# One transformer layer on one core: modulation joined to the projections, and the mixing stage's inputs loaded and scaled during attention

## The chip, the core and the metric

The kernel runs on one core of one Trainium2 chip. The core's engines are TensorE (PE in the rows, PEld for its weight loads), VectorE (DVE), ScalarE (ACT), GpSimd (POOL) and SyncE (SP), each with its own instruction stream; they meet through semaphores. The metric is the device time of one execution in microseconds (us). The kernel before took 2074.01 us, the median of three runs (2072.56 to 2074.69).

## The reference

Two batches of 2048 tokens with 512 features go through one layer: modulation from a conditioning vector, attention with grouped keys, and a mixture of eight experts of which each token takes two.

```python
mod = (_silu(L0_c) @ L0_wmod).reshape(L0_c.shape[0], 6, 1, -1)
sa, ca, ga, sb, cb, gb = (mod[:, 0], ..., mod[:, 5])
ga = (2 * (ga >= 0) - 1) * jnp.maximum(jnp.abs(ga), 0.25)   # gb likewise
h = _layernorm(x, axis=-1) * (1 + ca) + sa
x = x + ga * _L0_attn_ref(h, Wq, Wk, Wv, Wo)   # 16 heads in 4 groups, causal, bias -slope*sqrt(i-j)
h = _layernorm(x, axis=-1) * (1 + cb) + sb
x = x + gb * _L0_ffn_ref(h, ...)               # top 2 of 8 experts, silu between w1 and w2
```

All of it is float32 from the reference's side.

## The kernel before

The kernel is a chain of stages. Each is a block with one program per engine (`nc.Block()`), and a block starts when every engine has left the one before it and the semaphores of that one are cleared.

1. `modulation`: the 6 MB of `wmod` come in four pieces; TensorE multiplies the conditioning by them into six rows; VectorE finishes the rows one by one (L196 to L215); SyncE writes the rows to DRAM and reads them back spread over 128 partitions into `rows_bc` (`spread`, L167). The weights and the first eight tiles of `x` for the next stage are requested in between (`fetch`).
2. `projections`: 32 token tiles in 8 groups of four (`SUP`). For a group VectorE takes statistics (`statistics`, L290), centres each tile and shifts it with two instructions that read `rows_bc` (`norm`, L282), TensorE turns the tile (`transposes`, L401), ScalarE copies the turned tile to `p_ht` (L341), TensorE runs six products per group (`project`, L409: four of queries, one of keys, one of values). ScalarE (L350) and VectorE (L304) split queries and keys into a high and a low part, which ScalarE's queue writes to DRAM. TensorE handles group s while the others prepare group s+1.
3. `attention`: 64 pairs of query blocks. SyncE first loads an identity, the distance table, keys and queries, then each engine runs an order written out by hand over pairs and key blocks. GpSimd spreads the reciprocals (`widen`, L582) and stores each finished pair (`store`, L591), and at the end waits until all stores have landed (L603).
4. A block of its own sets the unused part of `w2` to zero on VectorE (L1604).
5. `mix_and_gate`: SyncE loads the output weights `g_wo` twice, small constants, and per token tile the attention output `g_ot` and `x`. VectorE multiplies the weights by `ga` (L925), and TensorE's first product waits for these eight instructions (L873). Then per tile: product, residual, layer norm, turn, gate.
6. `route` sorts tokens by expert into 72 tiles of 128 slots.
7. `run_experts`: 72 tiles; for each GpSimd gathers rows, TensorE and the others compute, and GpSimd adds the result into the output by an indirect transfer (L1521), which waits for the one before it to have landed (L1519).

Of the kernel before, what the change touches and what calls it, by code (L numbers as in the profile page):

```python
# [7 lines left out]
F32 = mybir.dt.float32  # L8
# [8 lines left out]
P = 128  # L17
# [11 lines left out]
SA, CA, GA, SB, CB, GB = range(6)  # L29
# [38 lines left out]
class LayerNorm:  # L68
# [66 lines left out]
def modulation(nc, c_t, wmod, mod_dram, rows_bc, fetch, rest_in):  # L135


    with ExitStack() as ctx:
        m = Mem(nc, ctx)
        ct = m.sb("m_ct", [P, C, B])  # L140
        th = m.sb("m_th", [P, C, B])
        act_c = m.sb("m_act", [P, C, B])
        w = m.sb("m_w", [P, C, 6 * DM])
        row = m.sb("m_row", [P, 6, DM])
        mag = m.sb("m_mag", [P, 2, DM])
        sgn = m.sb("m_sgn", [P, 2, DM])
        pm = m.ps("m_pm", [P, 6, DM])
        c_in = m.sem("c_in")
        w_in = [m.sem(f"w_in{k}") for k in range(C)]
        tanh_done = m.sem("tanh_done")  # L150
        silu_step = m.sem("silu_step")
        mod_done = m.sem("mod_done")
        row_step = m.sem("row_step")
        rows_done = m.sem("rows_done")
        mod_out = m.sem("mod_out")
        bc_in = m.sem("bc_in")

        with nc.Block() as block:

            @block.sync  # L160
            def _(sp):
                sp.dma_start(ct[:], c_t.rearrange("(k p) b -> p k b", p=P)).then_inc(c_in, 16)
                for k in range(C):
                    sp.dma_start(w[:, k, :], wmod[k * P:(k + 1) * P, :]).then_inc(w_in[k], 16)
                fetch(sp)

                def spread(rows, arrived):  # L167

                    sp.wait_ge(rows_done, rows[-1] + 1)
                    for v in rows:  # L170
                        q = 32 * (v % 4)
                        sp.dma_start(mod_dram[v], row[q:q + B, v, :]).then_inc(mod_out, 16)
                    sp.wait_ge(mod_out, (rows[-1] + 1) * 16)
                    for v in rows:
                        for b in range(B):
                            sp.dma_start(rows_bc[:, b, v, :], mod_dram[v, b, :].partition_broadcast(P)).then_inc(arrived, 16)


                spread((SA, CA), bc_in)
                spread((GA, SB, CB, GB), rest_in)  # L180
                sp.wait_ge(bc_in, 2 * B * 16)

            @block.scalar
            def _(act):
                act.wait_ge(c_in, 16)
                nc.scalar.activation(th[:], ct[:], ACT.Tanh, scale=0.5).then_inc(tanh_done, 1)

            @block.vector
            def _(dve):
                dve.wait_ge(tanh_done, 1)  # L190

                nc.vector.scalar_tensor_tensor(out=act_c[:], in0=th[:], scalar=1.0, in1=ct[:],
                                               op0=ALU.add, op1=ALU.mult).then_inc(silu_step, 1)
                dve.wait_ge(silu_step, 1)
                nc.vector.tensor_scalar(act_c[:], act_c[:], 0.5, None, ALU.mult).then_inc(silu_step, 1)
                for v in range(6):  # L196
                    q = slice(32 * (v % 4), 32 * (v % 4) + B)
                    dve.wait_ge(mod_done, v + 1)
                    if v in (SA, SB):
                        nc.vector.tensor_copy(row[q, v, :], pm[q, v, :]).then_inc(rows_done, 1)  # L200
                    elif v in (CA, CB):
                        nc.vector.tensor_scalar(row[q, v, :], pm[q, v, :], 1.0, None, ALU.add).then_inc(rows_done, 1)
                    else:

                        k = v // 3
                        nc.vector.tensor_scalar(sgn[q, k, :], pm[q, v, :], 0.0, 2.0,
                                                ALU.is_ge, ALU.mult).then_inc(row_step, 1)
                        dve.wait_ge(row_step, 3 * k + 1)
                        nc.vector.scalar_tensor_tensor(out=mag[q, k, :], in0=sgn[q, k, :], scalar=-1.0,
                                                       in1=pm[q, v, :], op0=ALU.add, op1=ALU.mult).then_inc(row_step, 1)  # L210
                        dve.wait_ge(row_step, 3 * k + 2)
                        nc.vector.tensor_scalar(mag[q, k, :], mag[q, k, :], 0.25, None, ALU.max).then_inc(row_step, 1)
                        dve.wait_ge(row_step, 3 * k + 3)
                        nc.vector.scalar_tensor_tensor(out=row[q, v, :], in0=sgn[q, k, :], scalar=-1.0,
                                                       in1=mag[q, k, :], op0=ALU.add, op1=ALU.mult).then_inc(rows_done, 1)  # L215

            @block.tensor
            def _(pe):
                pe.wait_ge(silu_step, 2)
                for k in range(C):  # L220
                    pe.wait_ge(w_in[k], 16)
                    for v in range(6):
                        q = 32 * (v % 4)
                        last = nc.tensor.matmul(pm[q:q + B, v, :], act_c[:, k, :], w[:, k, v * DM:(v + 1) * DM],
                                                start=(k == 0), stop=(k == C - 1), tile_position=(0, q))
                        if k == C - 1:
                            last.then_inc(mod_done, 1)


RX_P = 8  # L230


def projections(nc, x, xt, x_in, wq, wk, wv, idn, q_scale, weights_in, rest_in, rows_bc, v_all, q_dram, k_dram):

    RX, RH, RT, RO, RS = RX_P, 4, 2, 4, 2
    BODY = 2 * SUP  # L240
    ITEMS = G + 2
    PAIRS = G + 1
    with ExitStack() as ctx:
        m = Mem(nc, ctx)
        ln = LayerNorm(m, "p", SUP)
        hn = m.sb("p_hn", [P, RH, DM])
        ht = m.sb("p_ht", [P, 2, C, WIDE])
        hi = m.sb("p_hi", [P, RS, WIDE], F32R)
        lo = m.sb("p_lo", [P, RS, WIDE], F32R)
        tp = [m.ps(f"p_tp{k}", [P, C, P]) for k in range(RT)]  # L250
        po = [m.ps(f"p_po{k}", [P, WIDE]) for k in range(RO)]

        norm_done = m.sem("norm_done")
# [9 lines left out]
        with nc.Block() as block:  # L263

            @block.sync
            def _(sp):

                sp.wait_ge(rest_in, 4 * B * 16)

                with sp.Fori(1, NT // BODY) as n:  # L270
                    for l in range(BODY):

                        sp.wait_ge(norm_done, n * BODY + l + 1)
                        sp.dma_start(xt[:, l % RX, :], x[bass.ds(n * (BODY * P) + l * P, P), :])\
                          .then_inc(x_in[l % RX], 16)

            @block.vector
            def _(dve):
                dve.sem_inc(norm_done, RX)
                dve.sem_inc(lo_done, PAIRS)  # L280
# [9 lines left out]
                def statistics(n, u):  # L290

                    for j in range(SUP):
                        l = u * SUP + j
                        dve.wait_ge(x_in[l % RX], (n + 1) * 16)
                        ln.statistics(nc, xt[:, l % RX, :], j)
                    ln.deviation(nc, dve, n * 2 + u)

                def split(n, u, item):

                    slot = (u * PAIRS + item) % RS  # L300
                    bank = (u * ITEMS + item) % RO

                    dve.wait_ge(hi_done, n * (2 * PAIRS) + u * PAIRS + item + 1)
# [5 lines left out]
                def body(n, more):  # L309
                    for u in range(2):  # L310
                        ahead = u == 0 or more
                        after = (n, 1) if u == 0 else (n + 1, 0)
                        if ahead:
                            statistics(*after)
# [6 lines left out]
                for j in range(SUP):  # L321
                    norm(0, j)
# [1334 lines left out]
```

## Time and profile before

| | us |
|---|---|
| median of three runs | 2074.01 |
| the profiled execution | 2075.65 |
| its span, first to last instruction | 2073.9 |
| TensorE busy | 1895.8 |
| VectorE busy | 1510.5 |
| ScalarE busy | 1219.2 |
| GpSimd busy | 301.5 |

The profile is of one execution. A busy time says how long an engine had an instruction in it; whether that time matters depends on whether the others wait for it just there. The times in the rows count from the span's start. "Idle before" in brackets tells how long an engine stood still before a row and what released it.

### The profile page before, as it was taken

The numbers are of one execution on the slowest core, as the hardware profiler recorded it, in microseconds if no ns is written. First come the engines' busy times: TensorE is split into PE (matmuls) and PEld (weight loads), VectorE is DVE, ScalarE is ACT, GpSimd is POOL, SyncE is SP. The second block draws the span as 40 slices with busy tenths as digits, with TensorE's granted clock in tenths as the row PEclk, the third lists the DMA queues.
The fourth block names the chain that finished last, engine by engine and source line by source line (L and its number), as shares of the span: only waits on it lengthen the run. The fifth ranks groups of instructions, "written<-read, shape, count | busy, mean of one in ns | idle before, by whom it ended". The sixth has DMA issues, their size and how long they took to land. (4 is left out here: it accounts for less than half of the span.)

```text
span 2073.9 us, 49163 instructions
## 1 busy us (share of the span) xinstructions
PE 1895.8 (91%) x17520; PEld 1366.2 (66%) x17521; DVE 1510.5 (73%) x3313; ACT 1219.2 (59%) x2287; POOL 301.5 (15%) x340
## 2 busy tenths in 40 slices
PE   2999699999999999999999999959884599999996
PEld 0555378888888888888888888835453355555553
DVE  3555188888888888888888888837775566666665
ACT  0222189999999999999999999901112422222221
POOL 0000000001010000000000000000000145444553
PEclk7999889999999999999999999979985699999998
DMA  7443512121121121211211211045767155555554
GB/s 274 144 151 132 157 31 68 32 53 48 50 52 51 30 71 30 71 30 50 50 50 31 69 40 40 9 162 180 225 200 236 36 93 92 94 92 91 92 94 61
DMA packets 119231, 184.64 MB, mean 89 GB/s; under 512 B 19469, under 2 KB 70669, under 8 KB 116249
## 3 DMA queue, kind: packets, MB, share of 16 engines
q1 hardware_dynamic: 78072, 97.48, 16.9%
q0 software_dynamic: 20224, 46.74, 11.9%
q10 hardware_dynamic: 20736, 37.76, 5.1%
q8 instruction: 126, 2.06, 0.4%
q14 instruction: 73, 0.59, 0.1%
HBM read 116.63 MB, written 65.30 MB: 88 GB/s over the span
## 5 line engine op out<-in xcount | busy, mean ns | idle before, releaser
L747 PE MATMUL a_t<-a_idn,a_xs 128*128 128x128 f32 x4352 | 630.6, 277 | 3.9 <-ACT a_pt L686 2.0
L670 ACT ACTIVATE a_xs<-a_xs,a_mn 128x1664 f32<-128x1664 f32 (+15 forms) x512 | 613.4, 1199 | 25.5 <-DVE a_mn L621 22.1
L621 DVE CUSTOM_DVE_ANT_0 a_xs<-a_s,a_dist 128x1024 f32<-128x1024 f32 (+7 forms) x512 | 497.7, 982 | 118.2 <-PE a_s L722 115.7
L747 PEld LDWEIGHTS a_t<-a_idn,a_xs 128*128 128x128 f32 x4352 | 494.9, 141 | 108.9 <-issue 49.0
L722 PE MATMUL a_s<-a_kp,a_qp 128*128 128x512 f32 (+3 forms) x1280 | 448.3, 416 | 23.8 <-DMA a_qp<-q_dram 18.2
L686 ACT ACTIVATE a_pt<-a_t 128x512 f32<-128x512 f32 x704 | 409.0, 595 | 83.9 <-PE a_t L747 78.8
L631 DVE COPY a_pt<-a_t 128x512 f32<-128x512 f32 x384 | 264.1, 688 | 58.1 <-PE a_t L747 56.0
L759 PE MATMUL a_o<-a_pt,v_all 128*32 128x128 f32 x8704 | 290.9, 275 | 0.0
L759 PEld LDWEIGHTS a_o<-a_pt,v_all 128*32 128x32 f32 x8704 | 221.9, 109 | 61.7 <-issue 47.0
L722 PEld LDWEIGHTS a_s<-a_kp,a_qp 128*128 128x128 f32 x1280 | 205.5, 193 | 42.6 <-DVE a_mn L621 21.5
L621 DVE CUSTOM_DVE_ANT_0 a_xs<-a_s,a_dist,a_mn 128x1024 f32<-128x1024 f32 (+7 forms) x256 | 206.9, 808 | 1.1 <-PE a_s L722 1.0
L587 POOL COPY a_recw<-a_rec 128x256 f32<-128x256 f32 x64 | 25.6, 401 | 1248.3 <-DVE a_rec L637 1248.3
L1387 PE MATMUL e_py<-w,e_hzt 128*128 x432 | 197.2, 592 | 0.7 <-ACT e_hzt L1425 0.7
L1369 PE MATMUL e_pz<-w,e_xtt 128*128 x576 | 183.1, 461 | 0.0
L1432 ACT ACTIVATE e_th<-e_z 128x352 f32<-128x352 f32 x72 | 35.7, 496 | 205.6 <-DVE e_z L1465 205.6
L881 PE MATMUL g_pp<-g_wo,g_ot 128*128 (+1 forms) x256 | 121.4, 623 | 32.5 <-DVE g_wo L925 23.6
L1521 POOL DMA_INDIRECT out<-e_ys,slot_row x72 | 115.1, 1598 | 203.8 <-DMA out<-e_ys,slot_row 184.9
L1387 PEld LDWEIGHTS e_py<-w,e_hzt 128*128 128x128 f32 x432 | 82.0, 190 | 84.8 <-issue 69.8
L1512 POOL DMA_INDIRECT e_xt<-h_dram,slot_token x72 | 92.0, 1278 | 297.1 <-PEq L1346 275.4
L1369 PEld LDWEIGHTS e_pz<-w,e_xtt 128*128 128x128 f32 x576 | 104.4, 191 | 46.0 <-issue 0.5
L422 PE MATMUL p_po<-p_ht,p_wq 128*128 128x512 f32 x256 | 117.6, 605 | 0.8 <-ACT p_ht L341 0.8
L1483 DVE SCALAR_TENSOR_TENSOR e_part<-e_yb,e_xt,rows_bc 128x512 f32<-128x512 f32 x144 | 102.0, 749 | 16.2 <-DVE e_yb L1477 16.2
(142 smaller groups left out, 1556.9 us busy)
## 6 DMA issues: line engine op xcount, KB each, us to landing
a_qp<-q_dram SPq DMA_DIRECT2D x256, 128.0 KB, 3.2
p_xt<-x SPq DMA_DIRECT2D x32, 256.0 KB, 3.2
q_dram<-p_hi ACTq DMA_DIRECT2D x32, 256.0 KB, 2.5
q_dram<-p_lo ACTq DMA_DIRECT2D x32, 256.0 KB, 2.8
a_kp<-k_dram SPq DMA_DIRECT2D x32, 256.0 KB, 5.9
o_dram<-a_os POOLq DMA_DIRECT2D x128, 64.0 KB, 1.8
g_ot<-o_dram SPq DMA_DIRECT2D x32, 256.0 KB, 3.5
g_xt<-x SPq DMA_DIRECT2D x32, 256.0 KB, 2.8
```

The costliest lines, as they stand in the source:

```text
L422: last = nc.tensor.matmul(po[bank][:], w, ht[:, u, c, :], start=(c == 0), stop=(c == C - 1))
L621: nc.vector.tensor_tensor_reduce(out=xs[:, n % XR, r, row:row + b - a], in0=sp_ps[hs % 2][:, 0:b - a], in1=dst[:, off + a:off + b], scale= ...
L631: nc.vector.tensor_copy(pt[:, s % PR, :], bank(n, b)[:]).then_inc(copied["D"], 1)
L670: nc.scalar.activation(xs[:, n % XR, r, a:b], xs[:, n % XR, r, a:b], ACT.Exp, scale=-1.0, bias=mn[:, n % XR, r, 1 + small:2 + small], accu ...
L686: nc.scalar.activation(pt[:, s % PR, :], bank(n, b)[:], ACT.Copy).then_inc(copied["A"], 1)
L722: last = nc.tensor.matmul(sp_ps[hs % 2][:, c - a:e - a], qp[:, pair.load % 2, r, h // 2, qb % 2 * P:(qb % 2 + 1) * P], kp[:, pair.u % 2, c ...
L747: last = nc.tensor.transpose(bank(n, b)[:, r * P:(r + 1) * P], xs[:, n % XR, r, b * P:(b + 1) * P], idn[:])
L759: last = nc.tensor.matmul(op[r * D:(r + 1) * D, small, :], v_all[:, pair.batch * NB + c, pair.group * D:(pair.group + 1) * D], pt[:, s % P ...
L881: last = nc.tensor.matmul(pp[l % RP][:], ot[:, l % RO, g, :], w, start=(g == 0), stop=(g == G - 1))
L1369: last = nc.tensor.matmul(pz[l % 2][:, 0:HF], xtt[:, l % 2, c, :], w1[:, c, bass.ds(e * HF, HF)], start=(c == 0), stop=(c == C - 1))
L1387: last = nc.tensor.matmul(py[l % 2][:], hzt[:, l % 2, c * P:(c + 1) * P], w2[:, c, bass.ds(e * DM, DM)], start=(c == 0), stop=(c == len(HC ...
L1521: pool.indirect_dma_start(out, bass.IndirectOffsetOnAxis(ap=slot_row[:, k:k + 1], axis=0), ys[:, k % RY, :], None, bounds_check=(NT + 1) * ...
```

## The change

- Modulation and projections become one block, `project_inputs`, written out without loops. SyncE asks for four tiles of `x` first, then for the columns of `wmod` that hold SA and CA, then for the projection weights, and last for the other two thirds of `wmod`.
- SA and CA are no longer spread over partitions: the two rows are copied to SBUF, turned on TensorE into columns (`first_rows`, `columns`), and ScalarE applies them while it copies the turned tile: four instructions of 128x128 with scale and bias in place of one of 128x512. VectorE's two instructions per tile become one (`whiten`).
- The other four rows are computed after group 0 (`side_rows` on TensorE, `other_rows` on VectorE); GpSimd's queue spreads them.
- Attention's constants, first keys and first queries are requested by SyncE inside the projections (`prefetch`), after the q and k of the first batch have landed.
- The mixing stage's weights and constants are loaded during attention, after the first unit's queries. GpSimd multiplies the weights by `ga` after its `widen(8)`. Eight tiles of `g_ot` are loaded at the end of SyncE's attention program. GpSimd no longer waits at the end of attention for its stores; SyncE waits for them before it loads the second batch.
- The block that only sets `w2` to zero is gone; GpSimd does it at the start of mixing.
- The experts handle 71 tiles, in the last round 11 in place of 12.

```diff
-    def norm(n, l):
-        dve.wait_ge(tp_done, n * BODY + l + 1)
-        ln.centre(nc, hn[:, l % RH, :], xt[:, l % RX, :], l % SUP, row_of(rows_bc, n, CA)).then_inc(norm_done, 1)
-        dve.wait_ge(norm_done, RX + n * BODY + l + 1)
-        ln.shift(nc, hn[:, l % RH, :], l % SUP, row_of(rows_bc, n, SA)).then_inc(h_done, 1)
+    def norm(k):
+        if k >= RH:
+            dve.wait_ge(tp_done, k - RH + 1)
+        ln.whiten(nc, hn[:, k % RH, :], xt[:, k % RX, :], k % SUP).then_inc(h_done, 1)
+    def whiten(self, nc, out, src, j):
+        return nc.vector.tensor_scalar(out, src, self.mean[:, j, 0:1], self.rstd[:, j:j + 1], ALU.subtract, ALU.mult)
...
+    def columns():
+        for v in range(2):
+            dve.wait_ge(first_done, v + 1)
+            nc.vector.tensor_copy(first[0:B, v, :], pm[v][0:B, :]).then_inc(first_copied, 1)
+        dve.wait_ge(turned, 1)
...
-    nc.scalar.activation(ht[:, u, :, j * P:(j + 1) * P], tp[l % RT][:], ACT.Copy).then_inc(ht_done, 1)
+    for c in range(C):
+        last = nc.scalar.activation(ht[:, s % 2, c, j * P:(j + 1) * P], tp[k % RT][:, c, :], ACT.Identity,
+                                    scale=cols[:, CA, c, b:b + 1], bias=cols[:, SA, c, b:b + 1])
...
+    for k in range(RX, NT):
+        load(k)
+        if k == NT - SUP:
+            for slot in range(RS):
+                sp.wait_ge(stage_out[slot], LOADS // B * PAIRS // RS * 32)
+            prefetch(sp)
...
+    for s in range(LOADS):            # VectorE
+        if s + 1 < LOADS:
+            statistics(s + 1)
...
+        if s == 0:
+            other_rows()
...
+    def scale(self, nc, pool, rows_bc):
+        pool.wait_ge(self.wo_in, B * 16)
+        for b in range(B):
+            for g in range(G):
+                nc.gpsimd.tensor_tensor(self.wo[:, b * G + g, :], self.wo[:, b * G + g, :], rows_bc[:, b, GA, :],
+                                        ALU.mult).then_inc(self.wo_scaled, 1)
...
                     if n:
                         store(n - 1)
+                    if n == PAIRS_U:
+                        mixer.scale(nc, pool, rows_bc)
                 store(PAIRS - 1)
-                for k in range(2):
-                    pool.wait_ge(o_out[k], PAIRS // 2 * 32)
...
+                for l in range(RX):
+                    sp.dma_start(xt[:, l, :], x[l * P:(l + 1) * P, :]).then_inc(x_in[l], 16)
+                fetch(sp, 0)
...
-                for k in range(ST):
-                    if k + LEAD < ST:
+                for k in range(TILES):
+                    if k + LEAD < TILES:
```

TensorE at the start, before: the six modulation rows into `m_pm`, then, in the next block, the turns of the first four tiles, then the products of group 0.

```order
L217 UNCONDITIONAL_BRANCH
L224 MATMUL m_pm<-m_w,m_act 2x512 x24
L158 UNCONDITIONAL_BRANCH
L395 UNCONDITIONAL_BRANCH
L406 MATMUL p_tp<-p_idn,p_hn 128x128 x16
```

TensorE at the start, in the change, up to the first products of group 0 and 1; `m_first` holds the two rows that are turned, `g_ot` is the buffer that now also serves as `p_ht`.

```order
L369 UNCONDITIONAL_BRANCH
L376 MATMUL p_tp<-p_idn,p_hn 128x128 x8
L384 MATMUL m_pm<-m_w,m_act 2x512 x8
L391 MATMUL m_pm<-p_idn,m_first 128x2 x8
L376 MATMUL p_tp<-p_idn,p_hn 128x128 x8
L416 MATMUL p_po<-g_ot,p_wq 128x512 x4
...
L420 MATMUL p_po<-p_wv,g_ot 128x128 x16
L400 MATMUL m_pm<-m_w,m_act 2x512 x16
L416 MATMUL p_po<-g_ot,p_wq 128x512 x4
```

Of 24 modulation products 8 stay ahead of group 0, and 16 now stand between the values of group 0 and the first product of group 1.

VectorE between group 0 and group 1, before: the last split of a group (`p_lo`) and behind it at once the statistics for the group to come.

```order
L304 SCALAR_TENSOR_TENSOR p_lo<-p_po,p_hi 128x512
L294 ISA
L89 BN_STATS p_stats<-p_xt 128x6 x4
L94 ISA
L97 BN_AGGR p_mean<-p_stats 128x2 x4
```

VectorE at the same place in the change; the four rows L281 to L289 stand a second time behind L278, and then come the statistics, the eight short rows to `p_rstd`, and the first `whiten` of tile 8.

```order
L296 SCALAR_TENSOR_TENSOR p_lo<-p_po,p_hi 128x512
L281 TENSOR_SCALAR m_sgn<-m_pm 2x512
L284 SCALAR_TENSOR_TENSOR m_mag<-m_sgn,m_pm 2x512
L287 TENSOR_SCALAR m_mag<-m_mag 2x512
L289 SCALAR_TENSOR_TENSOR m_row<-m_sgn,m_mag 2x512
L276 COPY m_row<-m_pm 2x512
L278 TENSOR_SCALAR m_row<-m_pm 2x512
...
L90 BN_STATS p_stats<-g_wo 128x6 x4
```

The ten row instructions, and the wait for TensorE's 16 products ahead of them, now stand in front of the statistics of group 2.

SyncE around the joint of projections and attention, before: constants, keys and queries follow the branch into the attention block (L552).

```order
L263 UNCONDITIONAL_BRANCH
L552 UNCONDITIONAL_BRANCH
L554 DMA a_idn<-ident 128x128
L555 DMA a_dist<-dist 128x2048
L562 DMA a_kp<-k_dram 32x2048 x4
```

SyncE there in the change; L620 is the branch into attention.

```order
L209 DMA g_wo<-x 128x512 x21
L498 DMA a_idn<-ident 128x128
L499 DMA a_dist<-dist 128x2048
L504 DMA a_kp<-k_dram 32x2048 x4
L511 DMA a_qp<-q_dram 32x4x256 x8
L209 DMA g_wo<-x 128x512 x3
L202 UNCONDITIONAL_BRANCH
L620 UNCONDITIONAL_BRANCH
L511 DMA a_qp<-q_dram 32x4x256 x24
L542 DMA g_wo<-wo_t 128x4x512 x2
```

The four loads that attention's first product needs stand ahead of the last three tiles of `x`, two branches earlier than before; the output weights stand behind the first unit's queries.

## Rows read from the trace of the kernel before

**Rows 1.** Windows: each engine's busy time, granted clock, DMA share, three stages.
```profile
101.40:195.40 94.00, 90.89 (x355) 50.65 (x354) 52.81 (x109) 26.15 (x44) 0.00 (x0) 1.00 0.45 145
...
280.00:600.00 320.00, 318.57 (x4279) 265.36 (x4278) 277.00 (x606) 295.47 (x531) 27.12 (x55) 1.00 0.19 48
...
1632.00:2074.00 442.00, 416.34 (x1512) 241.67 (x1512) 278.00 (x437) 110.00 (x217) 207.07 (x144) 0.97 0.50 87
```

**Rows 2.** Timeline of the start (start, duration, engine and line, idle before).
```profile
8.25 6.43 PE L224 MATMUL m_pm<-m_w,m_act 128*2 128x512 f32 x24 [8.25 <-DMA m_w<-wmod]
...
9.06 0.13 PEld L224 LDWEIGHTS m_pm<-m_w,m_act 128*2 128x2 f32 x2 [0.70 <-issue]
9.91 0.13 PEld L224 LDWEIGHTS m_pm<-m_w,m_act 128*2 128x2 f32 x2 [0.72 <-issue]
...
19.17 1.89 PE L224 MATMUL m_pm<-m_w,m_act 128*2 128x512 f32 x12 [1.77 <-DMA m_w<-wmod]
...
52.46 6.54 PE L422 MATMUL p_po<-p_ht,p_wq 128*128 128x512 f32 x8 [0.78 <-ACT p_ht L341]
```

**Rows 3.** Windows: the granted clock (third from the end) as group 0 starts.
```profile
54.00:56.00 2.00, 2.00 (x3) 0.66 (x2) 1.26 (x6) 0.00 (x0) 0.00 (x0) 0.50 0.02 4
```

**Rows 4.** Timeline: VectorE's modulation rows, GA's first and GB's last.
```profile
21.65 0.69 DVE L206 TENSOR_SCALAR m_sgn<-m_pm 2x512 f32<-2x512 f32 x1
...
23.09 0.42 DVE L212 TENSOR_SCALAR m_mag<-m_mag 2x512 f32<-2x512 f32 x1
...
27.58 0.68 DVE L214 SCALAR_TENSOR_TENSOR m_row<-m_sgn,m_mag 2x512 f32<-2x512 f32 x1
```

**Rows 5.** Timeline: from one group's values to the next group's first turn.
```profile
82.31 0.66 PE L406 MATMUL p_tp<-p_idn,p_hn 128*128 128x128 f32 x4 [0.81 <-DVE p_hn L126]
...
193.26 2.46 DVE L89 BATCH_NORM_STATS2 p_stats<-p_xt 128x6 f32<-128x512 f32 x4
...
195.40 3.60 PE L422 MATMUL p_po<-p_ht,p_wq 128*128 128x512 f32 x8
...
197.73 0.75 DVE L121 SCALAR_TENSOR_TENSOR p_hn<-p_xt,p_mean,rows_bc 128x512 f32<-128x512 f32 x1
...
199.33 0.66 PE L406 MATMUL p_tp<-p_idn,p_hn 128*128 128x128 f32 x4 [0.33 <-DVE p_hn L126]
```

**Rows 6.** Timeline: ScalarE through one product and one turned tile.
```profile
203.46 0.69 ACT L350 ACTIVATE p_hi<-p_po,p_q_scale 128x512 fp32r<-128x512 f32 x1 [1.33 <-PE p_po L422]
...
205.88 0.60 ACT L341 ACTIVATE p_ht<-p_tp 128x512 f32<-128x512 f32 x1 [1.74 <-DVE p_lo L304]
...
207.33 0.69 ACT L350 ACTIVATE p_hi<-p_po,p_q_scale 128x512 fp32r<-128x512 f32 x1 [0.85 <-PE p_po L422]
```

**Rows 7.** Lines: ScalarE's 128x128 with a bias column; GpSimd's copy (count, busy, mean ns).
```profile
L587 POOL COPY a_recw<-a_rec 128x256 f32<-128x256 f32 x64 | 25.6, 401 | 1248.3 <-DVE a_rec L637 1248.3
...
L1164 ACT ACTIVATE r_signs<-r_picked,r_between 128x128 f32<-128x128 f32 x72 | 25.5, 371 | 32.0 <-PE r_picked L1144 32.0
```

**Rows 8.** Timeline: the joint of projections and attention.
```profile
241.85 1.28 ACT L670 ACT_TABLE_LOAD   x1 [1.87 <-PEq L65]
...
257.52 2.04 PE L722 MATMUL a_s<-a_kp,a_qp 128*128 128x512 f32 x4 [18.18 <-DMA a_qp<-q_dram]
```

**Rows 9.** Timeline: the joint of attention and mixing.
```profile
1358.15 1.06 POOL L595 DMA_DIRECT2D o_dram<-a_os  x2 [9.38 <-DVE a_os L644]
1363.80 3.47 DVE L1604 MEMSET w<- 32x4096 f32 x1 [5.94 <-PEq L65]
...
1380.88 26.81 PE L881 MATMUL g_pp<-g_wo,g_ot 128*128 128x512 f32 x56 [23.57 <-DVE g_wo L925]
```

**Rows 10.** DMA issues of the page: size, median us from issue to landing.
```profile
o_dram<-a_os POOLq DMA_DIRECT2D x128, 64.0 KB, 1.8
```

**Rows 11.** Line L1521, GpSimd's indirect adds, with first and last start.
```profile
L1521 POOL DMA_INDIRECT out<-e_ys,slot_row x72: 1547/1586/1932, 1655.7 to 2065.6; - x72
...
  DMA out<-e_ys,slot_row: 184.9, 69
```

More of the change, by code:

```diff
@@ L155, in modulation @@
         mod_out = m.sem("mod_out")
[L156 to L227, printed above, removed]
@@ L230 @@
[L230 to L253, printed above, removed]
+        rest_in = m.sem("rest_in")
@@ L266, in _, with load @@
             def _(sp):
[L268 to L275, printed above, removed]
+                def load(k):
+                    if k >= RX:
+                        sp.wait_ge(h_done, k - RX + 1)
+                    sp.dma_start(xt[:, k % RX, :], x[k * P:(k + 1) * P, :]).then_inc(x_in[k % RX], 16)
@@ L290, in statistics @@
-                def statistics(n, u):
-                    for j in range(SUP):
[L293 to L303, printed above, removed]
+                dve.wait_ge(tanh_done, 1)
@@ L307, in split @@
                                                    op1=ALU.subtract).then_inc(lo_done, 1)
[L309 to L314, printed above, removed]
-                        for item in range(PAIRS):
-                            if ahead and item < SUP:
-                                norm(after[0], after[1] * SUP + item)
-                            split(n, u, item)
@@ new lines, in _ @@
+                ln.root(nc, act, 0)
+                act.wait_ge(weights_in, 4 * 16)
+                act.wait_ge(cols_done, 2)
+                for j in range(SUP):
+                    transposed(j)
+                for s in range(LOADS):
+                    if s + 1 < LOADS:
+                        ln.root(nc, act, s + 1)
+                    for item in range(PAIRS):
+                        high(s, item)
+                        if s + 1 < LOADS and item < SUP:
+                            transposed((s + 1) * SUP + item)
+                    values(s)
@@ L492, in attention @@
+def attention(nc, keys, mixer, constants, rows_bc, q_dram, k_dram, o_dram, v_all):
     pairs = [Pair(n) for n in range(PAIRS)]
@@ L865, in _ @@
                     fetch(sp, n)
+            @block.gpsimd
+            def _(pool):
+                nc.gpsimd.memset(w2[HC[-1][1]:P, len(HC) - 1, :], 0.0).then_inc(zero_set, 1)
             @block.tensor
@@ L1493, in body @@
                 def body(n, more, first):
-                    for l in range(BODY):
-                        if l < BODY - 1 or more:
+                    count = BODY if more else REST
+                    for l in range(count):
+                        if l < count - 1 or more:
                             hidden(*ahead(n, l, 1))
@@ new lines, in build, with constants, prefetch @@
+        rows_bc = m.sb("rows_bc", [P, B, 4, DM])
+        mixer = Mixer(m, ctx)
+        def constants(sp):
+            mixer.constants(sp, wo_t, gate_w_t, gate_b, gate_bias, ident)
+        with ExitStack() as inner:
+            v_all = inner.enter_context(nc.sbuf_tensor("v_all", [P, NT, P], F32))
+            keys = Keys(m, inner)
+            def prefetch(sp):
+                keys.constants(sp, ident, dist)
+                keys.load_keys(sp, k_dram, 0)
+                keys.load_queries(sp, q_dram, 0)
+            project_inputs(nc, x, c_t, wmod, mod_dram, wq_t, wk_t, wv_t, ident, q_scales, rows_bc, v_all, q_dram, k_dram,
+                           mixer, prefetch)
+            attention(nc, keys, mixer, constants, rows_bc, q_dram, k_dram, o_dram, v_all)
```

483 lines of the change are left out of this document (286 added, 197 removed).

## The prediction

> **What bounds the kernel now.** I read the windows by stage first, to see which engine sets the pace in each, and then the timeline at the joints between stages, where nobody does. In the projections TensorE is busy 90.9 of 94 us, in attention 318.6 of 320 us at full clock; in the experts TensorE looks full too (416 of 442 us), but its matmuls are only queued there [rows 1]. What ends last in the experts is GpSimd's indirect add: before 69 of 72 adds it sat waiting for the add before to land [rows 11]. So inside projections and attention only TensorE's instructions count, in the experts the number of tiles, and elsewhere the time that TensorE stands still. The reader is to see three large stops: TensorE's first projection product comes at 52.46 us [rows 2]; attention's block opens at 241.85 but its first product is at 257.52 [rows 8]; and between attention's last store at 1358.15 and mixing's first product at 1380.88 lie 22.7 us [rows 9]. The change works on these stops and on the number of tiles, not on the pace inside the stages.
>
> **The change part by part.** *The start.* Before, all of wmod goes first: the first quarter is used at 8.25 and the last at 19.17, so three quarters (4.72 MB) take 10.9 us, 432 GB/s [rows 2]. In the change 1.05 MB of x, 0.07 MB of identity and 2.10 MB of wmod come first, 3.2 MB: the last piece at 8.25 + (3.2-1.57)/0.432 = 12.0 us. Statistics can start with the x tiles, whose last lands near 6.6; from the statistics to the first centring is 4.47 us [rows 5], so tiles 0 and 1 are normed by about 10 and, at 0.66 a turn or twice that at the lower clock [rows 5], turned by 12. Then eight matmuls for SA and CA: a pair of passes took 0.85 us (from 9.06 to 9.91 [rows 2]) at the lower clock, half at the upper. Group 0 before was still at 0.50, the 1.2 GHz level, 1.5 us after its start [rows 3], and its first eight passes took 6.54 us against 3.60 later [rows 2, 5]. I take four to five at 0.85 and the rest at 0.43: done at 17.5 (16 if all are fast, 19 if all are slow). Two copies of 0.69, eight tiny turns (1 us), two column instructions: 20.6. Then ScalarE copies four turned tiles, four instructions of 0.25 to 0.37 each [rows 7], 1.1 us a tile, 4.6 us in all. First product: 25.2 in place of 52.46, **-27.3** (bounds -24 to -29). The projection weights (4.8 MB in by 15.7 us) lie beside this.
>
> *What is put behind group 0.* The 16 other modulation products stand in TensorE's queue after group 0. Six took 1.89 us [rows 2]; four rounds over four column groups are between 1.7 and 5.0, I take 2.0. Behind them VectorE does the ten row instructions, which before ran from 21.65 to 28.26, 6.6 us [rows 4], and only then the statistics of group 2 (4.47 [rows 5]) and the first whiten (0.42, as the row with one SBUF source [rows 4], or 0.75 at most [rows 5]). So the first turn of group 2 is ready 11.7 us after TensorE left the 16 products. TensorE has one product of 3.60 to do meanwhile and stands 8.1 us. Queued behind that turn are all other products of group 1. This stop replaces one of 0.81 [rows 5]. After it TensorE begins at the lower clock again, as after the stop at the start: 6.54 - 3.60 = 2.9 us. Together 2.0 + 8.1 + 2.9 - 0.8 = **+12.2** (bounds +7, if the clock holds and the rows are quicker, to +16).
>
> *The later groups.* TensorE waits 0.81 for the shifted tile in the looped groups and 0.33 in the last that has a successor [rows 5]. With one instruction in place of two, and no loop registers, the tile is ready at 193.26 + 4.47 + 0.42 = 198.2, before the product that began at 195.40 ends at 199.0. Four waits of 0.81 and one of 0.33 go: **-3.6** (bounds 0 to -4). ScalarE covers the price: from one split to the turned tile is 2.42 us (203.46 to 205.88), the copy was 0.60 and 0.85 was left over of 3.87 [rows 6]. Four instructions at 0.37 make the copy 1.5 at most, 0.9 more, in four of six products of a group; the other two have no copy, so the cover holds, barely. If it is gone, see the first rival.
>
> *Attention's joint.* The block opens 1.87 us after the last engine left [rows 8]. What TensorE waited for was the load of queries; constants, keys and queries are now asked for three groups earlier. Next late is only ScalarE's table load of 1.28, behind TensorE's and VectorE's first pieces. 257.52 - 241.9 = **-15.6** (bounds -13, if a remnant is late, to -18, if TensorE also keeps its clock). The loads themselves move into group 4 or 5, where the DMA engines are 0.45 busy [rows 1]; a write delayed there by a few us meets two stage buffers, 7.7 us of cover.
>
> *Inside attention.* GpSimd multiplies eight times 128x512. It has no such row; a copy of 128x256 takes 0.401 [rows 7], so 0.8 each if only size counts, and 1.6 if two inputs double it: 6 to 13 us, between widen(8) and widen(9), a pair apart (from 257.52 to 1358.15 over 64 pairs, 17.2 us [rows 8, 9]). Nothing waits for it: 0 (bounds 0 and +6). The Trainium skill ("GPSIMD Engine Reference", 3.1 Elementwise) gives 4497 ns for a two-input add of 2048 elements; an estimate from it is 1.12 us here, 9 us in all, inside the two bounds, and no run here shows it. The Trainium skill ("SBUF — State Buffer", SBUF: two separate sides) says that VectorE and GpSimd share one pair of ports and that the later one is blocked for a whole instruction, if VectorE reads two SBUF inputs or uses both ports. By that rule attention's VectorE instructions, which read one operand from PSUM, would pass; the rival below takes the other case.
>
> *Mixing's joint.* Before, GpSimd's last store is issued by 1359.21 and lands in a median of 1.8 us [rows 10]; the memset block begins at 1363.80, then loads, eight scalings, and the first product at 1380.88 [rows 9]. In the change all inputs of the first product are there. From issue to the next block: 4.6 less the landing, 2.8, so 1362.0; **-18.9** (bounds -17, if the first x tiles hold the residuals, to -22). They are asked for at the block's start and the first product takes some 6 us at the lower clock, so they are hidden. The memset on GpSimd stands before nothing.
>
> *Experts.* 71 intervals between 1655.7 and 2065.6 make 5.77 us [rows 11]; one tile less, **-5.8**.
>
> Sum against the profiled execution of 2075.65: -27.3 + 12.2 - 3.6 - 15.6 - 18.9 - 5.8 = -59.0, 2016.6. The median of the runs is 1.6 below the profiled one, so **2015 us**.
>
> **Rivals.** *ScalarE becomes the bound of the projections.* If each of the four new copies costs as much as the old one of four times the size, 0.60, a product with a tile needs 2.42 + 2.4 = 4.8 us against TensorE's 3.87. Four of them, keys, values and root make about 23.5 us, and the late split pushes the statistics; about 2 us in each of 7 groups: 2029. Against it: 0.371 in the row for 128x128 [rows 7]. *The pieces of wmod don't land in order*, but share the engines with everything behind them: then SA and CA are ready with the whole of the 9 MB, near 26, and the first product comes near 37: 2027. Against it: the quarters before were used one after the other. *The clock stays up* at both later joints, since TensorE now stands 3 us there and not 18 or 23: 2.9 each: 2009. For it only that the stops are shorter; no row here shows a stop of that length between two busy stages. *VectorE is held by GpSimd's eight multiplications*: at most 8 x 1.6 x its 0.87 busy share [rows 1], 11 us, so up to 2026; against it that they are short beside the pair. *Slower than before*: the multiplications are so slow that widen(9) comes late, and TensorE, which needs it six key blocks after VectorE made the reciprocals, stops in pair 9. The cover is a pair and six of its 17 blocks, 23 us; each multiplication above that costs its time eight times over. To eat 59 us as well, each would have to take (23 + 59)/8 = 10.3 us, 13 times what the copy's row gives for that size [rows 7]; from there on the change loses, and at 14 us each the time would be 2015 + 112 - 23 = 2104. *The change doesn't do what it says* at a joint, for instance attention still waits for its queries: 2031.
>
> **How the numbers follow.** Forecast 0.60; clock up 0.17; ScalarE 0.06; pieces out of order 0.06; VectorE held 0.05; a joint that stays 0.03; slower 0.02; the rest 0.01. The forecast's own terms, taken with their bounds, reach from 2005 to 2026; with the clock case below and the three dearer ones above, 2003 to 2029 leaves out less than 2 in 10. All cases but the slower one end at least 1% below 2074; the measurement tells 0.2% from no change, so faster 0.96, same 0.02, slower 0.02.
>
> **What would show it.** In the new profile: first projection product at 25; TensorE idle about 8 us once, in group 1, released by the normed tile; no such wait in later groups; the groups 22.7 us apart; attention's first product within 1 us of the block's opening; mixing's first product 3 us after the last store was issued; 71 indirect adds at 5.8 us. The prediction fails if attention or mixing last more than 5 us longer from their own first product, or if ScalarE is what TensorE's products wait for in the projections.

## The result, and the profile after

The changed kernel takes 2027.31 us, the median of 4 runs (2024.96 to 2032.80), against 2074.35 (2072.56 to 2076.88) for the kernel before on the same chip: ratio 0.9776, 95% interval 0.9754 to 0.9799. The forecast was 2015, range 2003 to 2029. The profiled execution took 2024.96 with a span of 2022.9, so 50.7 us less than the profiled one of before, where the working gave 59.0.

The account by stretches, each cut at the same instructions in both traces; the change is after minus before, in us:

| Stretch | Before | After | Change | Forecast |
|---|---|---|---|---|
| start to first projection product | 52.46 | 28.32 | -24.1 | -27.3 |
| from there to the projections' last product | 186.9 | 201.2 | +14.3 | +8.6 |
| TensorE idle at attention's joint | 18.18 | 2.43 | -15.8 | -15.6 |
| attention's first product to mixing's first product | 1123.4 | 1104.7 | -18.7 | -18.9 |
| from there to the first expert addition | 274.8 | 277.4 | +2.6 | 0 |
| first expert addition to the end | 418.2 | 408.8 | -9.4 | -5.8 |
| sum | | | -51.1 | -59.0 |

The start, in the timeline of the kernel after (start, duration, engine and line, idle before), against [rows 2]:
```profile
11.04 1.94 PE L376 MATMUL p_tp<-p_idn,p_hn 128*128 128x128 f32 x8 [11.04 <-DVE p_hn L127]
12.91 7.79 PE L384 MATMUL m_pm<-m_w,m_act 128*2 128x512 f32 x16
21.47 0.65 PE L391 MATMUL m_pm<-p_idn,m_first 2*128 2x2 f32 x8 [0.77 <-DVE m_first L265]
...
22.49 5.68 ACT L327 ACTIVATE g_ot<-p_tp,m_cols 128x128 f32<-128x128 f32 x16 [13.19 <-DVE m_cols L269]
...
28.32 5.27 PE L416 MATMUL p_po<-g_ot,p_wq 128*128 128x512 f32 x8 [1.70 <-ACT g_ot L327]
```
The two rows of the modulation are eight products, which stand in the trace as 16 passes, and take 7.79 us; ScalarE's 16 copies take 5.68. TensorE loads weights (PEld) for each pass, so the loads tell the pace; first after, then before:
```profile
13.71 0.13 PEld L384 LDWEIGHTS m_pm<-m_w,m_act 128*2 128x2 f32 x1 [0.72 <-issue]
14.53 0.09 PEld L384 LDWEIGHTS m_pm<-m_w,m_act 128*2 128x2 f32 x1 [0.69 <-issue]
14.96 0.09 PEld L384 LDWEIGHTS m_pm<-m_w,m_act 128*2 128x2 f32 x1 [0.34 <-issue]
```
```profile
15.94 0.09 PEld L224 LDWEIGHTS m_pm<-m_w,m_act 128*2 128x2 f32 x2 [0.33 <-issue]
16.37 0.09 PEld L224 LDWEIGHTS m_pm<-m_w,m_act 128*2 128x2 f32 x2 [0.34 <-issue]
```
After, one load comes every 0.43 us from 14.53 to the end, and only the first ones are 0.82 apart. Before, at the same pace of 0.43, two loads come at a time. The granted clock (third from the end) reads 1.00, the 2.4 GHz level, over the whole stretch:
```profile
13.00:18.00 5.00, 5.00 (x11) 1.00 1.09 355
18.00:20.60 2.60, 2.60 (x7) 1.00 1.08 422
```
In the trace of before it reads 1.00 as well, where the steps are 0.85 [rows 2]:
```profile
8.00:12.00 4.00, 3.75 (x16) 0.51 (x20) 0.00 (x0) 0.00 (x0) 0.00 (x0) 1.00 0.99 421
```
So this column doesn't show why the first steps take twice as long, in either kernel.

Behind group 0 and into group 1, TensorE's timeline:
```profile
52.58 3.61 PE L400 MATMUL m_pm<-m_w,m_act 128*2 128x512 f32 x32
56.12 3.70 PE L416 MATMUL p_po<-g_ot,p_wq 128*128 128x512 f32 x8
68.01 1.11 PE L376 MATMUL p_tp<-p_idn,p_hn 128*128 128x128 f32 x4 [8.18 <-DVE p_hn L127]
68.92 5.38 PE L416 MATMUL p_po<-g_ot,p_wq 128*128 128x512 f32 x8
```
The 16 other modulation products, 32 passes, take 3.61: 0.11 a pass, where a pass of the start takes 0.43. The stop of 8.18 stands where it was forecast (8.1). The product behind it takes 5.38 where one at the upper clock takes 3.60.

Then two first turns, of groups 2 and 4, without a wait (before, such a turn waited 0.3 to 0.8 in every one of these groups [rows 5]):
```profile
92.76 0.60 PE L376 MATMUL p_tp<-p_idn,p_hn 128*128 128x128 f32 x4
...
137.75 0.60 PE L376 MATMUL p_tp<-p_idn,p_hn 128*128 128x128 f32 x4
```
They lie two groups apart, 22.50 us each; before it was (199.33 - 82.31)/5 = 23.40 [rows 5].

What no term of the prediction holds comes in group 4. SyncE, ScalarE and TensorE from 137 to 168 us:
```profile
138.09 0.43 SPq L499 DMA_DIRECT2D a_dist<-dist  x1
138.56 2.85 SPq L504 DMA_DIRECT2D a_kp<-k_dram  x4
...
139.90 1.50 ACTq L345 DMA_DIRECT2D q_dram<-p_lo  x1
...
141.46 5.00 SPq L511 DMA_DIRECT2D a_qp<-q_dram  x8
...
151.19 0.69 ACT L338 ACTIVATE p_hi<-p_po,p_q_scale 128x512 fp32r<-128x512 f32 x1 [4.28 <-DMA q_dram<-p_lo]
...
153.17 0.66 PE L376 MATMUL p_tp<-p_idn,p_hn 128*128 128x128 f32 x4 [3.64 <-DVE p_hn L127]
...
160.72 0.60 ACT L338 ACTIVATE p_hi<-p_po 128x512 fp32r<-128x512 f32 x1 [1.80 <-DMA q_dram<-p_lo]
...
167.03 0.66 PE L376 MATMUL p_tp<-p_idn,p_hn 128*128 128x128 f32 x4 [1.07 <-DVE p_hn L127]
```
SyncE asks for some 3 MB (distances, keys, queries) within 9 us. The low part whose issue began at 139.90 has not landed when ScalarE needs its stage buffer; ScalarE waits until 151.19, so the split and the next whitening are late, and TensorE stops. The DMA issues of 137 to 172 us (size, median us from issue to landing) show why:
```profile
q_dram<-p_hi ACTq DMA_DIRECT2D x5, 256.0 KB, 5.3
q_dram<-p_lo ACTq DMA_DIRECT2D x5, 256.0 KB, 7.5
```
Between 90 and 132 us the same writes landed in 2.7 and 4.0.

The two later joints, POOL's and TensorE's timeline, against [rows 8, 9], and the granted clock behind each (third from the end):
```profile
231.98 1.21 PE L782 MATMUL a_s<-a_kp,a_qp 128*128 128x512 f32 x4 [2.43 <-PEq L66]
...
1332.16 1.07 POOL L655 DMA_DIRECT2D o_dram<-a_os  x2 [9.38 <-DVE a_os L704]
1335.93 3.51 POOL L914 MEMSET w<- 32x4096 f32 x1 [2.71 <-POOLq L66]
1336.68 8.59 PE L930 MATMUL g_pp<-g_wo,g_ot 128*128 128x512 f32 x13 [5.37 <-DVEq L967]
```
```profile
234.00:240.00 6.00, 5.26 (x9) 2.45 (x10) 5.21 (x11) 3.71 (x3) 0.00 (x0) 0.50 0.67 130
...
1337.00:1341.00 4.00, 4.00 (x5) 1.51 (x5) 0.00 (x0) 1.09 (x1) 2.44 (x1) 0.50 0.90 280
```
Attention's first product now waits for the block's opening alone, and mixing's comes 4.5 us after the start of the last stores, before 22.7. Stops of 2.4 and 5.4 us were still followed by the lower level, 0.50.

GpSimd's multiplications in attention, and the experts' additions, by line, the latter against [rows 11]:
```profile
L552 POOL TENSOR_TENSOR g_wo<-g_wo,rows_bc x8: 1264/1277/1287, 392.7 to 401.4; 128x512 f32<-128x512 f32 x8
```
```profile
L1570 POOL DMA_INDIRECT out<-g_wo,slot_row x71: 1552/1594/1758, 1614.1 to 2014.8; - x71
```
A multiplication takes 1.277 us, between the bounds of 0.8 and 1.6. The additions lie (2014.8 - 1614.1)/70 = 5.72 us apart.

### The profile page after: what moved, and what is told of

Its sections match the earlier page's. It is cut to its first block and busy times, and to the rows that moved or that the text cites. A ratio compares the mean times of both kernels' runs of the same rounds, so it can differ in the third digit from the quotient of the medians.

```text
span 2022.9 us, 48500 instructions
## 1 busy us (share of the span) xinstructions
PE 1892.9 (94%) x17507; PEld 1368.3 (68%) x17508; DVE 1468.4 (73%) x3267; ACT 1244.5 (62%) x2380; POOL 306.3 (15%) x360
## 5 line engine op out<-in xcount | busy, mean ns | idle before, releaser
L1570 POOL DMA_INDIRECT out<-g_wo,slot_row x71 | 113.3, 1595 | 211.6 <-DMA out<-g_wo,slot_row 168.8
L1561 POOL DMA_INDIRECT e_xt<-h_dram,slot_token x71 | 78.4, 1104 | 273.7 <-issue 273.7
L416 PE MATMUL p_po<-g_ot,p_wq 128*128 128x512 f32 x256 | 118.2, 608 | 1.7 <-ACT g_ot L327 1.7
L1531 DVE SCALAR_TENSOR_TENSOR e_part<-e_yb,e_xt,rows_bc 128x512 f32<-128x512 f32 x142 | 100.5, 749 | 15.6 <-DVE e_yb L1525 15.6
```

What stands on the lines that cost most here:

```text
L416: last = nc.tensor.matmul(po[bank][:], w, ht[:, s % 2, c, :], start=(c == 0), stop=(c == C - 1))
L1570: pool.indirect_dma_start(out, bass.IndirectOffsetOnAxis(ap=slot_row[:, k:k + 1], axis=0), ys[:, k % RY, :], None, bounds_check=(NT + 1) * ...
```

## The experiments

Four things were open: what the unforeseen stop costs and whether the early loads cause it; whether the rows in one piece are the stop at 68; what the start's 3.1 us are worth; and whether the terms of mixing and of the experts are what they were taken for. All kernels are edits of the changed kernel, and the code shown of them is shortened. Beside e1 to e4 the kernel before took 2072.73 us and not 2074.35, so differences of their medians to the changed kernel's 2027.31 hold some 1.6 us of that; the ratios don't.

**e1: the early loads back at attention's start.**
```
-    if k == NT - SUP:
-        for slot in range(RS):
-            sp.wait_ge(stage_out[slot], LOADS // B * PAIRS // RS * 32)
-        prefetch(sp)
 # attention, SyncE:
+    keys.prefetch(sp)
     for u in range(UNITS):
```


> Undone: the prefetch of attention's first block (identity, distances, first keys and queries, some 3 MB), issued again at attention's start. Theory (the prefetch beside the q writes makes them land late and so stops TensorE in groups 4 and 5): ScalarE's 4.28 us wait for the DMA at its fifth group's p_hi and TensorE's 3.64 us for p_hn are gone, every group from the second on takes 22.5 us, the writes land in under 4 us; attention's joint grows by about 15.6 us. Sum about -6.8 + 15.6 = +8.8 us over the 2027.3 of the changed kernel, so 2036. Rival (the writes of that stretch are late by themselves): both waits stay, and only the joint is added, 2043. Second rival (the joint was short of DMA no more): under 2027.

Measured 2035.92 us (4 runs), ratio to before 0.9817 (0.9801 to 0.9834), 8.6 above the changed kernel (8.5 by the ratios). TensorE has no idle time over 0.6 us from 70 us to the joint, and there it waits:
```profile
242.04 2.05 PE L779 MATMUL a_s<-a_kp,a_qp 128*128 128x512 f32 x4 [17.97 <-DMA a_qp<-q_dram]
```
The writes of 137 to 172 us land in 2.4 and 2.9 (median). The first theory holds: the loads made the stop. Loading early is worth 15.5 at the joint and costs 6 to 7 in groups 4 and 5.

**e2: the same loads spread over groups 2, 5 and 6.**
```
 for k in range(RX, NT):
     load(k)
+    if NT - 12 <= k < NT - 8:      # distances, a quarter each
+        sp.dma_start(keys.dst[:, part], dist[:, part])...
+for s in range(4):
+    sp.wait_ge(h_done, NT - RX + 1 + s);  keys.load_key_part(sp, k_dram, s)
+for s in range(4):
+    sp.wait_ge(h_done, NT - SUP + 1 + s); keys.load_query_part(sp, q_dram, s)
```


> The same 3 MB, spread: the distances in four pieces behind the tile loads of group 2, the first keys one piece behind each whitened tile of group 5, the first queries two pieces behind each of group 6. Theory (it is the bunching of loads on the 16 DMA engines that holds the writes back past the two stage buffers): no wait of ScalarE for the DMA over 1 us in groups 4 to 6, groups of 22.5 us, attention's first product 6.8 us earlier, 2020.5 us. Rival (the same bytes cost the same wherever they run beside writes): the stop is shared out over more places, 2027. Second rival (the last queries come too late for attention): the joint idles more than the 2.4 us of now and the sum is over 2022.

Measured 2016.99 (4 runs), ratio 0.9736 (0.9718 to 0.9753). From the first projection product to attention's first product it takes 225.26 - 28.46 = 196.8 where the changed kernel takes 203.7: 6.9 us, as the theory has it. The medians are 10.3 apart, 8.3 by the ratios; the profiled spans are 7.1 apart. What is left over is not in the traces. TensorE's stretch in which the stop was, and the writes of 137 to 172 us:
```profile
149.50 0.60 PE L385 MATMUL p_tp<-p_idn,p_hn 128*128 128x128 f32 x4
149.94 3.60 PE L425 MATMUL p_po<-g_ot,p_wk 128*128 128x512 f32 x8
153.37 3.73 PE L429 MATMUL p_po<-p_wv,g_ot 128*128 128x128 f32 x32
```
```profile
q_dram<-p_lo ACTq DMA_DIRECT2D x7, 256.0 KB, 4.0
```
It was when the bytes moved, not how many. This edit moves the loads apart and also into later groups; which of the two frees the writes was not tried. The Trainium skill ("DMA: Bandwidth & Descriptors", Queues, rings and completion order) says that each DMA engine goes round between the queues that have work for it, a packet at a time. With it agrees that ScalarE's writes were slowed (4.0 to 7.5 us) and not stopped while SyncE's queue was full.

**e3: the four other rows, one behind each low part of group 1.**
```
 split(s, item)
-    if s == 0:
-        other_rows()
+        if s == 1 and item < SIDE:
+            other_rows([(SB, GA, GB, CB)[item]])
```


> VectorE's 10 instructions for the four other rows of the modulation, 6.6 us, stand no longer in one piece ahead of group 2's statistics, but one row behind each of the first four low parts of group 1. Theory (the piece is the stop: it delays the statistics, so the whitening, so the transposes): TensorE's idle 8.2 us at 68.0 is gone and the product behind it takes 3.6 us and not 5.4: -10 us, 2017. Rival (VectorE has no room between the low parts of group 1, 2.7 us each, beside the whitening): the wait is shared out, at most -4 us, 2023. Second rival (the clock falls at another place instead): -8 us, 2019.

Measured 2017.61 (4 runs), ratio 0.9737 (0.9721 to 0.9753), 9.7 below the changed kernel (8.1 by the ratios; in the traces, from the first projection product to attention's, 225.32 - 29.16 = 196.2 for 203.7). TensorE's timeline through group 1:
```profile
57.35 3.70 PE L416 MATMUL p_po<-g_ot,p_wq 128*128 128x512 f32 x8
60.88 0.60 PE L376 MATMUL p_tp<-p_idn,p_hn 128*128 128x128 f32 x4
...
69.40 0.66 PE L376 MATMUL p_tp<-p_idn,p_hn 128*128 128x128 f32 x4 [0.61 <-DVE p_hn L127]
69.90 3.60 PE L416 MATMUL p_po<-g_ot,p_wq 128*128 128x512 f32 x8
```
The stop is down to 0.61 and the product behind it is at 3.60: the theory. The stop in group 4 is there as before (4.33 us), so the two have separate causes.

**e4: VectorE takes two of the first four tiles' copies.**
```
 # ScalarE
-for j in range(SUP):
+for j in range(0, SUP, 2):
     transposed(j)
 # VectorE, behind columns()
+for k in range(1, SUP, 2):
+    for c in range(C):
+        nc.vector.tensor_scalar(ht[:, 0, c, ...], tp[k % RT][:, c, :], cols[:, CA, c, 0:1], cols[:, SA, c, 0:1], ALU.mult, ALU.add)
```


> In the first group alone VectorE takes tiles 1 and 3 of the modulated copies out of PSUM, beside ScalarE with tiles 0 and 2 (all later groups as they were). Theory (the 16 copies of 128x128 in a row, 5.7 us, set the first product): the first product at about 25.8 instead of 28.3, -2.5 us, 2024.8. Rival (the last weights or the transposes of tiles 2 and 3 set it): under 1 us, 2026.5 or more.

Measured 2026.68 (4 runs), ratio 0.9782 (0.9766 to 0.9798): no gain that shows. The first product came at 27.18, 1.1 us earlier, but group 1's first turn, six us later, began at 33.26 where it had been 33.43. The time is the one that the rival gave, but not for its reason: VectorE's last copy still released the first product. The copies did go faster (4.2 us instead of 5.7); the first product's own eight passes then took 6.25 instead of 5.27, at the lower clock. Counted from the turned rows, 0.6 us is left at group 1's first turn (33.26 - 21.89 for 33.43 - 21.47).

**e5: the three together.** Its edit is those of e2, e3 and e4.

> The three edits together: the prefetch spread, the other rows one behind each low part of group 1, VectorE beside ScalarE in the first group. Theory (two stops, each with its own cause, and a start that the clock gives back): both stops gone, no idle time of TensorE over 1.5 us between 35 us and attention's joint, attention's first product at about 232 - 6.7 - 6.7 = 218.6, and 2007 us. Rival (the stops share a cause, the writes' way to memory, so that the gains overlap): 2012 or more.

Measured 2010.70 (2010.24 to 2011.40, 4 runs), ratio 0.9693 (0.9677 to 0.9709). Attention's first product is at 217.31, 14.7 before that of the changed kernel, and no idle time of TensorE over 1.1 us is left in the groups. The gains add up there. The total is 3.7 above what was expected, which had been added up from the differences of medians, 10.3 and 9.7; the 8.3 and 8.1 that the ratios give make 16.4, and e5 is 16.3 below the changed kernel, run again beside it (e8).

**e6: 72 expert tiles.**
```
-TILES = ROUTES // P + E - 1
-LAST = TILES // BODY
+TILES = ROUTES // P + E
+LAST = (TILES - 1) // BODY
```


> The changed kernel with 72 expert tiles, as before; the last tile holds no token here. Theory (every tile costs the period of the scattered additions, whatever it holds): 72 additions 5.74 us apart, +5.8 us, 2033. Rival (the stage gained 9.4 us from the tile that went, as the two spans by themselves read): +9.4, 2036.7. Second rival (the last tile overlapped with the end): under +2, 2029.

Measured 2032.49 (4 runs), ratio 0.9794 (0.9778 to 0.9811); the changed kernel, run again beside it (e8), 2027.02: +5.5. All four runs (2029.64 to 2034.89) lie between the two rivals' times, 2029 and 2036.7. The theory holds: a tile costs its period.

**e7: GpSimd's scaling moved into the mixing stage.**
```
-    if n == PAIRS_U:
-        mixer.scale(nc, pool, rows_bc)
 # mixing, GpSimd:
+    mixer.scale(nc, pool, rows_bc)
+    pool.wait_ge(gbs_done, 1)
     nc.gpsimd.memset(...)
```


> The eight multiplications that scale the output weights stand at the start of the mixing stage on GpSimd again, ahead of the memset; the weights and first tiles are still loaded during attention. Theory (the early scaling is what took most of the joint away): attention as long as now, eight times 1.28 us between GpSimd's last store and the first product of mixing, so about 10 us more there, 2037. Rival (the stage's opening and the loads of tiles hide it): under +5, 2032. Second rival (the multiplications slowed attention when they stood in it): attention's length falls by a microsecond or more, and the sum is under +9.

Measured 2034.66 (4 runs), ratio 0.9807 (0.9791 to 0.9824), 7.6 above e8. GpSimd and TensorE at the joint:
```profile
1335.75 1.07 POOL L655 DMA_DIRECT2D o_dram<-a_os  x2 [9.39 <-DVE a_os L702]
1339.63 9.80 POOL L552 TENSOR_TENSOR g_wo<-g_wo,rows_bc 128x512 f32<-128x512 f32 x8 [2.82 <-POOLq L66]
...
1349.54 2.90 PE L930 MATMUL g_pp<-g_wo,g_ot 128*128 128x512 f32 x3 [14.63 <-POOL g_wo L552]
```
From the last pair of stores to the first product it is 13.8 instead of 4.5: left at the joint, GpSimd's scaling would have cost 9.3 us. That isn't the scaling's share of the 18.7 gained, since before VectorE did it there, in half the time and behind a load:
```profile
1375.88 4.90 DVE L925 TENSOR_TENSOR g_wo<-g_wo,rows_bc 128x512 f32<-128x512 f32 x8 [8.61 <-DMA g_wo<-wo_t]
```
So some 4.9 is the scaling; the other 13.8 is the wait for the stores, the block that set `w2` to zero and the loads, and none of these was tried alone. From attention's first product to those last stores it is 1100.5 here, 1100.2 with the multiplications inside: they cost attention nothing. The Trainium skill ("SBUF — State Buffer", SBUF: two separate sides) has VectorE and GpSimd block each other only in certain cases, such as a VectorE instruction with two SBUF inputs. In this case eight multiplications of 1.277 us inside attention brought no loss, so no blocking that counts shows.

**e8: the changed kernel again.**

> The changed kernel as it is, for the comparison with the others on one chip: 2027, with TensorE's stops of 8.2 us at 68 and of 3 to 4.5 us at 145 to 155 both there.

Measured 2027.02 (4 runs), ratio 0.9772 (0.9756 to 0.9788), with both stops (8.18 and 5.66 us, the second longer than expected). Here the first addition comes 274.9 us after mixing's first product, and from there it is 411.4 to the end.

**e9: e5 with products for nobody in the gaps of the start.**
```
 last.then_inc(turned, 1)
+filler(3)      # matmul(pm[1], idn, wm[:, 0, 0:DM]), read by nobody
 ...
     transposes(k)
+filler(2)
```


> All three edits as before, and five products whose results nobody reads (128x512 each) on TensorE in the gaps of the start: three behind the turned rows, two behind the transposes of tiles 2 and 3. Theory (in the run of the three edits TensorE idled 2.0 and 1.6 us there, the granted clock fell to 0.5 until about 32 us, and this took back what VectorE's copies had given): the clock stays at 1.00 from 22 to 34 us, the first product of group 0 is where it was, 27.2, but group 1's first transposes come at about 32 instead of 33.3, -1.3 to -2.5 us, 2008.5. Rival (the clock of that stretch does not follow what TensorE does just before): clock at 0.5 from 26 to 31 us all the same, 2010.7 or, with the products in the way, 2011.5.

Measured 2008.97 (2006.80 to 2009.78, 4 runs), ratio 0.9685 (0.9667 to 0.9704). The windows from 26 to 32 us (PE's busy time first, granted clock third from the end), first of e5, then of e9:
```profile
26.00:28.00 2.00, 0.79 (x1) 0.50 (x2) 2.00 (x6) 0.66 (x2) 0.00 (x0) 0.50 0.99 414
28.00:30.00 2.00, 2.00 (x4) 0.77 (x3) 1.82 (x7) 0.00 (x0) 0.00 (x0) 0.50 1.00 374
30.00:32.00 2.00, 2.00 (x4) 0.92 (x3) 1.55 (x7) 0.21 (x1) 0.00 (x0) 0.50 0.76 279
```
```profile
26.00:28.00 2.00, 2.00 (x6) 0.87 (x5) 2.00 (x5) 0.00 (x0) 0.00 (x0) 1.00 1.03 426
28.00:30.00 2.00, 2.00 (x5) 0.57 (x3) 1.49 (x9) 0.20 (x1) 0.00 (x0) 1.00 0.98 373
30.00:32.00 2.00, 0.82 (x6) 0.69 (x6) 1.88 (x6) 0.69 (x1) 0.00 (x0) 1.00 0.85 307
```
The clock stays up, as the theory has it, and the first product's eight passes take 3.67 us instead of 6.11. From the turned rows to group 1's first turn it is 31.21 - 20.51 = 10.7 us, in e5 33.16 - 21.81 = 11.35: only 0.65 of it shows, since now the next whitened tile is late (1.18 us of waiting). In the profiled execution of e9 the rows were also turned 1.3 us earlier than in that of e5, ahead of any of the added products. So the 1.7 us to e5 in the time is at the edge of what the runs can tell.

**e10: e2 and e3 alone.**

> The prefetch spread and the other rows between the low parts, without VectorE's copies in the first group. Theory (the copies' gain at the start is taken back by the slow clock): 2010.5, the same as all three edits within 1 us, group 1's first transposes at 33.4 to 34.3 us. Rival (the copies are worth what they bring the first product forward, 1.2 us or more): 2012 or more.

Measured 2009.82 (2009.02 to 2010.52, 4 runs), ratio 0.9687 (0.9669 to 0.9705): the same as e5 within 1 us, as the theory has it. In the time VectorE's copies are worth nothing that shows; counted from the turned rows, group 1's first turn comes 1.2 us earlier with them (11.35 in e5, 34.12 - 21.60 = 12.52 here). e9 and e10 beat both kernels, by 0.8 to 0.9% the changed one and by 3.1% the one before.

## Why the prediction was right, and where its sizes were off

The sign was right, the range held, and the three large stops went, by about what was forecast; the time is 12 us above the likeliest value. Of the 12, 8 stand in the stretches; the rest is that the profiled execution of before was slower than its median and that of after the quickest of its four.

Luck had a part in the range. It holds 2027.31 by 1.7 us. Its dear end was set by the rivals, and none of these came true; what filled the room is a stop that no term held. The 2005 to 2026 given for the forecast's own terms is also not the sum of their bounds: added up one by one these reach from about 2002 to 2036, and how the narrower span was come by isn't said. And one sign failed: "no such wait in later groups". By its own steps:

- *The start*, -27.3, came to -24.1. The step that failed is the price of the two rows: "a pair of passes took 0.85 us (from 9.06 to 9.91 [rows 2]) at the lower clock, half at the upper", taken for each of eight products, 5.5 us; they took 7.8. That the pace doubles was right: 0.85 and then 0.43 before, 0.82 and then 0.43 after. But before two passes fell into one step, and in the changed kernel a pass has its step alone, so a product of two passes costs 0.86 and not 0.43 at the quicker pace. The code has a likely reason: before, `modulation` gave its rows different column positions of TensorE (`tile_position`), as `side_rows` does after, and `first_rows` gives none. No run gave `first_rows` such positions, so the reason stays argued. Of the rest, the passes began 0.9 late, the steps from them to the copies took 1.8 instead of 3.1, and ScalarE's copies 5.7 instead of 4.6, the turns between them included. e4, e5 and e9 show what such microseconds are worth: TensorE's gaps of 2.0 and 1.6 us bring the clock down, and an earlier product then runs longer at the lower level.
- *Behind group 0*, +12.2: the stop was 8.18 for 8.1, the 16 products 3.6 for 2.0 ("four rounds over four column groups" are eight, since each product has two passes), the clock 1.8 for 2.9. e3 took 8 to 10 us back by moving VectorE's ten instructions alone, so it is the rows in one piece and not the products on TensorE that stop it.
- *The later groups*, -3.6: the waits went, and a group is 0.9 shorter, some 5.4 over six groups. ScalarE's four copies of a tile (1.50 us) stayed covered, so the first rival is out.
- *The loads moved into group 4 or 5* are the term that was missing: "a write delayed there by a few us meets two stage buffers, 7.7 us of cover". The cover was there and was too small. The mean DMA share of 0.45 [rows 1] hid that 3 MB asked for at once fill the engines (0.79 from 137 to 146 us, 1.05 to 152); the low part begun at 139.90 held its buffer for 11 us. Costed at nothing, it took 6.9 us (e2) with the clock's part of 1.7 in it.
- *Attention's joint*, -15.6, came to -15.8, and e1 gives 15.5 for it. *Inside attention*, 0: shown by e7. *Mixing's joint*, -18.9, came to -18.7; e7 shows that it would be half as much with GpSimd's scaling left there.
- *Experts*, -5.8: e6 gives 5.5. The 9.4 of the profiled execution are this and a period of 5.72 instead of 5.77 over 70 tiles; e8, the same kernel, has 5.76 and 411.4 for the stage, and e6 5.80. This 3 us, and the 2.6 of the stretch ahead (274.9 in e8, as before), are differences between executions.

Of the rivals, the clock that stays up (0.17) failed at both joints: 0.50 was granted behind stops of 2.4 and 5.4 us. The pieces of wmod came in order, GpSimd held nobody, and no joint stayed.

## What to carry to other kernels

A transfer that is moved off a joint lands beside other transfers: ask what else uses the DMA engines in those ten microseconds, not on the mean over a stage, and how long the buffers behind it may be held; spread over the places where a tile is finished anyway, the same bytes cost nothing here. Side work on an engine that is half idle can still stop the bound engine when it stands in one piece ahead of what that engine waits for; cut into pieces between its other work it left 0.6 us of an 8.2 us stop. A row of a trace that prices an instruction holds for the company it ran in: passes that took 0.16 us each in the company of others (1.89 for 12 [rows 2]) took 0.43 one by one. And time an engine gains before a stretch at the lower clock is not yet time gained: look at the granted clock on both sides first.

## What the runs showed of the hardware

- With its gaps of 2.0 and 1.6 us filled by products that nobody reads, TensorE kept the granted clock at 1.00 where it had fallen to 0.50 (e9 against e5).
- A 256 KB write from ScalarE's queue (the low part, issued behind a high part) landed in a median of 2.9 us with four tile loads beside it in 35 us (e1), in 4.0 with eight in 42 us, in 7.5 while 3 MB stood in SyncE's queue; issuing one of them then took ScalarE 1.50 us instead of 0.46.
- Products of two weight columns over 128x512 fp32 took TensorE 0.43 us a pass one after the other, and 0.11 a pass in `side_rows`, at a granted clock of 1.00 in both stretches.
- GpSimd multiplied two 128x512 fp32 tiles in 1.277 us, 14% above the 1.12 estimated before; two inputs cost 1.6 times what the copy's row gives for that size [rows 7].
